# Mamba scan on one core: three drives as TensorE products with diagonals, a turned input step, and one gate operation

## Chip, cores and metric

The kernel runs on one core of one Trainium2 chip, as a single program. The metric is device time in microseconds (us) from launch to end. Before the change the median of three runs is 4033.63 us (4031.01 to 4035.01).

## What is computed

The program is a small network over 64 sequences of 256 steps: a convolutional tokenizer, a Mamba block, a mixture of four experts, an attention and a second mixture of eight. The change touches only the selective scan in the Mamba block. Cut to what matters:

```python
A = -jnp.exp(A_log)                                   # (256 channels, 16 states)
def step(h, inp):
    dt_t, B_t, C_t, u_t = inp
    dA = jnp.exp(dt_t[..., None] * A)                 # the decay
    h = dA * h + (dt_t * u_t)[..., None] * B_t[:, None, :]   # dt*u*B is the drive
    y = jnp.einsum('bds,bs->bd', h, C_t)
    return (h, y)
y = scan(step) + D_param * u
y = y * silu(z)                                       # the gate
out = einsum('ble,de->bld', y, out_proj_w)
```

Each of the 256 channels has 16 states; B and C depend on the time step and the state, not on the channel. All numbers are float32.

## The kernel before

`scan` (L773) works through 32 pairs of sequences. A pair is 2 x 248 = 496 time steps (PAIR), laid along the free dimension; the 256 channels are two halves (KH) of 128 partitions. HALF is 124 steps. For each pair every engine runs its own `pair(t, s)`, which goes over the 16 states, n = 0 to 15. A state goes through these steps:

- SP loads B and C of the state, broadcast to all partitions, into one of 8 buffers `bc` (`load_rates`, L840; `refill`, L846, waits until the state 8 earlier is weighed).
- The drive dtu * B (992 columns for both halves): VectorE (DVE) in `make_drive` (L980), from a copy of dtu in PSUM; for the states of POOL_DRIVES, 5, 10 and 15, GpSimd (POOL) makes it in its own `make_drive` (L1034) from dtu in SBUF, LEAD = 4 states ahead.
- The decay exp(dt * A): ScalarE (ACT) in `feed` (L936), one instruction for each half, into a single PSUM buffer per half. It waits until the scan of the state before has read the buffer.
- The scan itself: DVE in `run` (L989), one TENSOR_TENSOR_SCAN for each half. DVE issues the drive of state n + 1, then the scans of state n.
- The weighting with C: POOL in `weigh` (L1048). It may run at most 4 states (DEPTH) ahead of the sums.
- The sum over states: TensorE (PE) in `add_up` (L885), a product with the identity that accumulates in `y_ps`.

Between pairs: DVE gates the pair before after its third scan (`gate`, L1006, two operations, one for each half); PE then starts the next accumulation with D * u (L912), projects the gated pair (`project`, L893) and goes on with the sums; ACT copies the projection out (`keep_out`, L945) and, behind the feed of state LAST, copies the next pair's dtu to PSUM (`keep_dtu`, L928); POOL makes dtu = dt * u of the next pair behind state 8 (`step_times_input`, L1029); SP loads the next pair's inputs (`load`, L835) once the gate is done.

The order of work is the order of the code in each engine's `pair`; semaphores join the queues. Every engine's queue is in order, so a wait holds everything behind it.

## Time and profile before

| | us |
|---|---|
| median of the runs | 4033.63 |
| the profiled execution | 4039.98 |
| its span | 4038.0 |
| PE busy, whole span | 3182.6 (79%) |
| DVE busy, whole span | 3015.8 (75%) |
| POOL busy, whole span | 2331.2 (58%) |
| ACT busy, whole span | 1689.8 (42%) |

The span runs from the first to the last instruction. The scan lies between about 644 and 2264 us of it. Matmul records overlap, since matmuls are pipelined, so that a record is longer than the distance to the next one. A row of the timeline merges neighbouring instructions of one kind: "x2" with 2.25 us are two instructions that took 2.25 us together.

### The profile page before, as it was taken

What the parts mean: (1) busy time and instruction counts of PE and PEld (TensorE: products, weight loads), DVE (VectorE), ACT (ScalarE), POOL (GpSimd) and SP (SyncE); (2) the same over time, 40 slices, a digit from 0 to 9 for tenths busy, and PEclk for the clock granted to TensorE, in tenths of its full rate; (3) what the DMA queues carried; (4) which work ended last, traced back from release to release, by engine and by line L of the source; (5) the groups of instructions that cost most, each with busy time, mean ns of one, the idle gap of its engine ahead of it and who ended that gap; (6) DMA issues with size and microseconds to landing.
All of it is one profiled execution on the core that took longest, in us unless ns stands there. A gap on an engine that the chain in (4) does not pass through costs nothing. (4 is left out here: it accounts for less than half of the span.)

```text
span 4038.0 us, 62057 instructions
## 1 busy us (share of the span) xinstructions
PE 3182.6 (79%) x16690; PEld 1830.4 (45%) x16690; DVE 3015.8 (75%) x4154; ACT 1689.8 (42%) x3130; POOL 2331.2 (58%) x1398
## 2 busy tenths in 40 slices
PE   7778995677777777777767586699988996699999
PEld 3435552233233233333323375466566776355555
DVE  5657997999999999999999576644454346556555
ACT  1216674444444444444444233344434333244443
POOL 4535777898998998998889575222211003122222
PEclk8888897998998998998999776699988996799999
DMA  2114445555555555555555222110010112333332
GB/s 58 58 51 149 173 183 194 195 196 190 199 194 193 199 194 193 194 196 193 197 199 194 64 83 64 35 26 25 24 31 21 32 34 53 72 76 76 68 76 57
DMA packets 203467, 475.51 MB, mean 118 GB/s; under 512 B 52248, under 2 KB 119176, under 8 KB 195208
## 3 DMA queue, kind: packets, MB, share of 16 engines
q1 hardware_dynamic: 203400, 474.69, 36.7%
q8 instruction: 33, 0.54, 0.1%
q14 instruction: 34, 0.28, 0.0%
HBM read 390.79 MB, written 79.74 MB: 117 GB/s over the span
## 5 line engine op out<-in xcount | busy, mean ns | idle before, releaser
L1055 POOL TENSOR_TENSOR scan.part<-scan.state,scan.bc 128x992 f32<-128x992 f32 x512 | 1159.3, 2292 | 165.8 <-DVE scan.state L1003 81.5
L889 PE MATMUL scan.y_ps<-scan.part,keep.ident 128*128 128x496 f32 x2048 | 968.2, 609 | 271.4 <-POOL scan.part L1055 271.3
L942 ACT ACTIVATE scan.decay_ps<-scan.ins,scan.a_neg 128x494 f32<-128x494 f32 x1024 | 689.9, 676 | 870.1 <-DVE scan.state L1003 870.1
L1003 DVE TENSOR_TENSOR_SCAN scan.state<-scan.decay_ps,scan.drive 128x496 f32<-128x496 f32 x832 | 927.7, 1160 | 0.0
L889 PEld LDWEIGHTS scan.y_ps<-scan.part,keep.ident 128*128 128x128 f32 x2048 | 371.4, 195 | 845.8 <-POOL scan.part L1055 530.3
L986 DVE TENSOR_TENSOR scan.drive<-scan.dtu_ps,scan.bc 128x992 f32<-128x992 f32 x416 | 481.0, 1156 | 7.0 <-ACT scan.dtu_ps L934 7.0
L2498 POOL TENSOR_TENSOR moe2.accT<-moe2.accT,moe2.wy 128x256 f32<-128x256 f32 x217 | 157.5, 726 | 442.5 <-DVE moe2.wy L2465 442.5
L2454 DVE TENSOR_SCALAR moe2.hid<-moe2.hid_ps,moe2.b 128x256 f32<-128x256 f32 x496 | 217.2, 479 | 190.2 <-PE moe2.hid_ps L2371 190.2
L2422 ACT ACTIVATE moe2.hid<-moe2.hid_ps,moe2.b 128x256 f32<-128x256 f32 x496 | 208.3, 471 | 341.8 <-PE moe2.hid_ps L2371 341.8
L2371 PE MATMUL moe2.hid_ps<-moe2.now,moe2.w 64*128 64x256 f32 x1984 | 283.8, 405 | 6.4 <-ACT moe2.now L2435 6.4
L912 PE MATMUL scan.y_ps<-scan.ins,scan.d_diag 128*128 128x496 f32 x128 | 114.6, 1051 | 213.7 <-DVE scan.gated L1010 187.4
L2382 PE MATMUL moe2.y_ps<-moe2.hid,moe2.w 128*64 128x256 f32 x1984 | 270.9, 394 | 7.6 <-DVE moe2.hid L2454 7.6
L2371 PEld LDWEIGHTS moe2.hid_ps<-moe2.now,moe2.w 64*128 64x128 f32 x1984 | 172.6, 187 | 105.5 <-issue 90.5
L1045 POOL TENSOR_TENSOR scan.pdrive<-scan.dtu,scan.bc 128x992 f32<-128x992 f32 x96 | 220.1, 2292 | 0.0
L1003 DVE TENSOR_TENSOR_SCAN scan.state<-scan.decay_ps,scan.pdrive 128x496 f32<-128x496 f32 x192 | 216.0, 1161 | 0.0
L325 PE MATMUL tok.taps_ps<-tok.xt,tok.w 128*128 128x506 f32 (+1 forms) x320 | 174.8, 701 | 11.2 <-DMA tok.knobs<-tok_alpha 10.7
L2382 PEld LDWEIGHTS moe2.y_ps<-moe2.hid,moe2.w 128*64 128x64 f32 x1984 | 121.2, 137 | 126.9 <-issue 91.0
L1792 ACT ACTIVATE moe1.a_sb<-moe1.a_ps,moe1.b 128x256 f32<-128x256 f32 x248 | 104.1, 471 | 153.4 <-PE moe1.a_ps L1732 153.4
L609 PE MATMUL min.xs_ps<-min.x,min.taps 64*128 64x248 f32 x1024 | 138.7, 429 | 30.0 <-DVE min.half_b L699 17.0
L2260 POOL TENSOR_TENSOR attend.oldb<-attend.old,attend.bo 128x256 f32<-128x256 f32 x31 | 22.6, 728 | 237.8 <-DMA attend.old<-h 237.8
L912 PEld LDWEIGHTS scan.y_ps<-scan.ins,scan.d_diag 128*128 128x128 f32 x128 | 36.6, 314 | 270.7 <-issue 263.3
L609 PEld LDWEIGHTS min.xs_ps<-min.x,min.taps 64*128 64x128 f32 x1024 | 118.2, 220 | 62.7 <-issue 54.3
(275 smaller groups left out, 5230.2 us busy)
## 6 DMA issues: line engine op xcount, KB each, us to landing
scan.bc<-rates SPq DMA_DIRECT2D x512, 496.0 KB, 4.4
scan.ins<-spill SPq DMA_DIRECT2D x32, 1488.0 KB, 8.0
spill<-min.kept SPq DMA_DIRECT2D x32, 992.0 KB
moe2.gates<-spread SPq DMA_DIRECT2D x62, 512.0 KB, 6.2
spill<-min.steps SPq DMA_DIRECT2D x32, 496.0 KB, 2.9
tok.xt<-xT SPq DMA_DIRECT2D x16, 512.0 KB, 8.7
tokens<-tok.h SPq DMA_DIRECT2D x16, 248.0 KB
tokens<-tok.xn SPq DMA_DIRECT2D x16, 248.0 KB
```

What stands on the lines that cost most here:

```text
L325: last = pe.matmul(taps_ps[a][:, :].rearrange("p (b t) -> p b t", b=2)[:, :, 0:steps], w[:, j, :], xt[s][:, 2 * a:2 * a + 2, j:j + steps], ...
L609: last = pe.matmul(xs_ps[:, b, part(k)], taps[rows[b], j, k * P:(k + 1) * P], x[s][rows[b], j:j + L], start=(j == 0), stop=(j == CONV - 1) ...
L889: last = pe.matmul(y_ps[k][:, 0:PAIR], ident[:, :], part[n % DEPTH][:, k, :], start=False, stop=(n == STATES - 1))
L942: act.activation(decay[k][:, :, 1:L], dt[:, :, 1:L], ACT.Exp, scale=a_neg[:, k, n:n + 1]).then_inc(decay_ready, 1)
L986: dve.tensor_tensor(drive[n % DEPTH][:, :, :], dtu_ps[:, :, 0:PAIR], over_tiles(bc[n % RING][:, 0, :], KH), ALU.mult).then_inc(driven, 1)
L1003: dve.tensor_tensor_scan(state[n % DEPTH][:, k, :], decay_ps[k][:, 0:PAIR], source[:, k, :], 0.0, ALU.mult, ALU.add).then_inc(scanned, 1)
L1045: pool.tensor_tensor(pdrive[at % 2][:, :, :], dtu[s][:, :, :], over_tiles(bc[n % RING][:, 0, :], KH), ALU.mult).then_inc(pool_driven, 1)
L1055: pool.tensor_tensor(part[n % DEPTH][:, :, :], state[n % DEPTH][:, :, :], over_tiles(bc[n % RING][:, 1, :], KH), ALU.mult).then_inc(parted, 1)
L2371: last = pe.matmul(hid_ps[e % 2][a][:, k * COLS:(k + 1) * COLS], w1[rows[a], at:at + P], now[s][rows[a], :], start=True, stop=True, skip_g ...
L2382: last = pe.matmul(y_ps[e % 2][a * D:(a + 1) * D, 0:COLS], w2[:, e, k, :], hid[e % 2][k][:, a, :], start=(k == 0), stop=(k == KE - 1))
L2422: last = act.activation(hid[e % 2][k][:, 0, :], hid_ps[e % 2][0][:, k * COLS:(k + 1) * COLS], ACT.Relu, bias=b1[:, e, k:k + 1])
L2454: last = dve.tensor_scalar(hid[e % 2][k][:, 1, :], hid_ps[e % 2][1][:, k * COLS:(k + 1) * COLS], b1[:, e, k:k + 1], 0.0, ALU.add, ALU.max)
```

## The change

- Three states, 8, 11 and 14 (PE_DRIVES), get their drive from PE. The identity dtu[c, t] * B[t] = sum over t' of dtuT[t', c] * diag(B)[t', t] turns a drive of 496 steps into four blocks (BLOCKS) of 124 steps for each half: eight float32 products with 124 rows, 128 stationary and 124 moving columns, into `shared_ps`. POOL's states are 5, 7 and 15. DVE makes 10 drives a pair instead of 13.
- PE turns the next pair's dtu (`turn`, 4 transposes for each half) behind the last sum of a pair. ACT copies it to `dtuT` behind its feed of state 3 (`keep_turned`, two copies of 124 x 512).
- SP loads B of the three states as columns (`load_columns`, three DMAs a pair, 124 x 4 single elements each); ACT lays them as diagonals (`lay`, four 124 x 124 copies for each state with a scale per partition) behind its feeds of states 0, 1 and 9.
- The decay of these three states goes to an SBUF tile of its own, `decay_sb`. Its feed waits for the PE-driven state before, and the feed behind it waits for one state less than usual.
- `shared_ps` (two banks) holds in turn the turned dtu, the three drives and the projection. So PE's product for state 8 waits for ACT's copy of the projection (behind feed 5) and those for 11 and 14 wait for the scans of 8 and 11. The projection waits for `keep_turned` of the pair that runs.
- On PE the products stand behind the sums of states 1, 6 and 9 (BEHIND), and the projection stands ahead of D * u.
- The gate is one operation of 992 columns, with `gated` and `y_ps` as one tile each.
- LAST is 13 instead of 14, so `keep_dtu` stands behind feed 13. `keep_out` stands behind feed 5 instead of 6. The `bc` loads of the three states bring C only.

```diff
--- before.py
+++ after.py
@@ -780,12 +780,16 @@
 
     DEPTH = 4
     RING = 8
-    POOL_DRIVES = (5, 10, 15)
+    POOL_DRIVES = (5, 7, 15)
+    PE_DRIVES = (8, 11, 14)
+    BLOCKS = PAIR // HALF
     LEAD = 4
     EARLY = 3
-    DVE_DRIVES = [n for n in range(STATES) if n not in POOL_DRIVES]
-    NDVE, NPOOL = len(DVE_DRIVES), len(POOL_DRIVES)
+    DVE_DRIVES = [n for n in range(STATES) if n not in POOL_DRIVES + PE_DRIVES]
+    NDVE, NPOOL, NPE = len(DVE_DRIVES), len(POOL_DRIVES), len(PE_DRIVES)
     LAST = DVE_DRIVES[-1]
+    BEHIND = {1: 8, 6: 11, 9: 14}
+    LAID_BEHIND = {0: 0, 1: 1, 9: 2}
     with Scope(nc, "scan") as sc:
         slots, halves = range(SLOTS), range(KH)
         a_log, a_neg = sc.sb("a_log", [P, KH, STATES]), sc.sb("a_neg", [P, KH, STATES])
@@ -800,13 +804,18 @@
         pdrive = [sc.sb(f"pdrive{r}", [P, KH, PAIR]) for r in range(2)]
         state = [sc.sb(f"state{r}", [P, KH, PAIR]) for r in range(DEPTH)]
         part = [sc.sb(f"part{r}", [P, KH, PAIR]) for r in range(DEPTH)]
-        gated = [sc.sb(f"gated{k}", [P, PAIR]) for k in halves]
+        gated = sc.sb("gated", [P, KH, PAIR])
         out_sb = [sc.sb(f"out_sb{s}", [P, ROWS * D]) for s in slots]
...
-        y_ps = [sc.bank(f"y_ps{k}") for k in halves]
-        out_ps = sc.bank("out_ps")
+        decay_sb = [sc.sb(f"decay_sb{k}", [P, PAIR]) for k in halves]
+        kept_decay = [tile[:, :].rearrange("p (b t) -> p b t", b=2) for tile in decay_sb]
+        y_ps = sc.ctx.enter_context(nc.psum_tensor("scan.y_ps", [P, KH, 512], F32))
+        shared_ps = sc.ctx.enter_context(nc.psum_tensor("scan.shared_ps", [P, KH, 512], F32))
+        dtuT = sc.sb("dtuT", [P, KH, BLOCKS, P])
+        bT = [sc.sb(f"bT{s}", [P, NPE, BLOCKS]) for s in slots]
+        diag = [sc.sb(f"diag{j}", [P, BLOCKS, HALF]) for j in range(NPE)]
 
...
+        bT_in = [sc.sem(f"bT_in{s}") for s in slots]
+        laid, pe_driven, turned, turned_kept, seen, asked = (
+            sc.sem(n) for n in ("laid", "pe_driven", "turned", "turned_kept", "seen", "asked"))
 
...
+                def load_columns(t, s):
+
+                    for j, n in enumerate(PE_DRIVES):
+                        sp.dma_start(bT[s][0:HALF, j, :],
+                                     rates[bass.ds(number(t, s), 1), n, 0, :].rearrange("a (q t) -> t (a q)", t=HALF),
+                                     allow_slow_non_contiguous=True).then_inc(bT_in[s], 16)
+
                 def load_rates(t, s, n):
 
+                    if n in PE_DRIVES:
+                        sp.dma_start(bc[n % RING][:, 1, :],
+                                     rates[bass.ds(number(t, s), 1), n, 1, :].broadcast_to([P, PAIR])
+                                     ).then_inc(bc_in[n % RING], 16)
+                        return
                     sp.dma_start(bc[n % RING][:, :, :].rearrange("p x c -> p (x c)"),
                                  rates[bass.ds(number(t, s), 1), n:n + 1].rearrange("a n x c -> (a n) (x c)")
                                  .broadcast_to([P, 2 * PAIR])).then_inc(bc_in[n % RING], 16)
@@ -846,6 +870,8 @@
                 def refill(t, s, n):
 
...
@@ -861,9 +887,11 @@
                         refill(t, s, n)
                     if not is_job(t, s, 0):
 
-                        sp.wait_ge(gated_ready, number(t, s) * KH)
+                        sp.wait_ge(gated_ready, number(t, s))
+                        sp.sem_inc(asked, 1)
                         if not is_job(t, s, PAIRS - 1):
                             load(*job_after(t, s))
+                            load_columns(*job_after(t, s))
                         store(*job_before(t, s))
                     for n in range(EARLY + 2, STATES):
                         refill(t, s, n)
@@ -872,6 +900,8 @@
...
+                for s in slots:
+                    load_columns(0, s)
                 all_jobs(sp, PAIRS, pair)
...
@@ -886,36 +916,73 @@
 
                     pe.wait_ge(parted, number(t, s) * STATES + n + 1)
                     for k in halves:
-                        last = pe.matmul(y_ps[k][:, 0:PAIR], ident[:, :], part[n % DEPTH][:, k, :], start=False,
+                        last = pe.matmul(y_ps[:, k, 0:PAIR], ident[:, :], part[n % DEPTH][:, k, :], start=False,
                                          stop=(n == STATES - 1))
                     last.then_inc(summed, 1)
 
                 def project(t, s):
 
-                    pe.wait_ge(out_kept, number(t, s))
+                    if not is_job(t, s, PAIRS - 1):
+
+                        pe.wait_ge(turned_kept, (number(t, s) + 2) * KH)
+
+                    pe.sem_inc(seen, 1)
                     for half in range(2):
                         for b in range(2):
                             for k in halves:
                                 at = b * L + half * HALF
-                                last = pe.matmul(out_ps[0:HALF, (2 * half + b) * D:(2 * half + b + 1) * D],
-                                                 gated[k][:, at:at + HALF], half_out[:, k, :], start=(k == 0),
+                                last = pe.matmul(shared_ps[0:HALF, 0, (2 * half + b) * D:(2 * half + b + 1) * D],
+                                                 gated[:, k, at:at + HALF], half_out[:, k, :], start=(k == 0),
                                                  stop=(k == KH - 1))
                     last.then_inc(out_done, 1)
 
+                def turn(t, s, k):
+
+                    pe.wait_ge(dtu_ready, number(t, s) + 1)
+                    if not is_job(t, s, 0):
+                        pe.wait_ge(scanned, ((number(t, s) - 1) * STATES + PE_DRIVES[-1]) * KH + KH + k + 1)
+                    for q in range(BLOCKS):
+                        last = pe.transpose(shared_ps[0:HALF, k, q * P:(q + 1) * P],
+                                            dtu[s][:, k, q * HALF:(q + 1) * HALF], ident[:, :])
+                    last.then_inc(turned, 1)
+
+                def make_drive(t, s, n):
+
+                    j = PE_DRIVES.index(n)
+                    pe.wait_ge(laid, (number(t, s) * NPE + j + 1) * BLOCKS)
+                    if j == 0:
+                        pe.wait_ge(turned_kept, (number(t, s) + 1) * KH)
+                        pe.wait_ge(out_kept, number(t, s))
+                    else:
+                        pe.wait_ge(scanned, (number(t, s) * STATES + PE_DRIVES[j - 1] + 1) * KH + KH)
+
+                    pe.sem_inc(seen, 1)
+                    for k in halves:
+                        for q in range(BLOCKS):
+                            last = pe.matmul(shared_ps[:, k, q * HALF:(q + 1) * HALF], dtuT[0:HALF, k, q, :],
+                                             diag[j][0:HALF, q, :], start=True, stop=True)
+                        last.then_inc(pe_driven, 1)
+
                 def pair(t, s):
                     if not is_job(t, s, 0):
 
-                        pe.wait_ge(gated_ready, number(t, s) * KH)
+                        pe.wait_ge(gated_ready, number(t, s))
+                        project(*job_before(t, s))
                     pe.wait_ge(ins_in[s], t * 16 + 16)
                     for k in halves:
 
-                        pe.matmul(y_ps[k][:, 0:PAIR], d_diag[k][:, :], ins[s][:, U, k, :], start=True, stop=False)
-                    if not is_job(t, s, 0):
-                        project(*job_before(t, s))
+                        pe.matmul(y_ps[:, k, 0:PAIR], d_diag[k][:, :], ins[s][:, U, k, :], start=True, stop=False)
                     for n in range(STATES):
                         add_up(t, s, n)
+                        if n in BEHIND:
+                            make_drive(t, s, BEHIND[n])
+                    if not is_job(t, s, PAIRS - 1):
+                        for k in halves:
+                            turn(*job_after(t, s), k)
+                for k in halves:
+                    turn(0, 0, k)
                 all_jobs(pe, PAIRS, pair)
...
@@ -935,18 +1002,40 @@
 
                 def feed(t, s, n):
 
-                    count = number(t, s) * STATES + n
+                    if n in PE_DRIVES:
+                        j = PE_DRIVES.index(n)
+                        before = number(t, s) * STATES + PE_DRIVES[j - 1] - (STATES if j == 0 else 0)
+                        if j == 0 and is_job(t, s, 0):
+                            before = -1
+                    else:
+
+                        before = number(t, s) * STATES + n - (2 if n - 1 in PE_DRIVES else 1)
                     for k in halves:
                         dt = ins[s][:, DT, k, :].rearrange("p (b t) -> p b t", b=2)
-                        act.wait_ge(scanned, count * KH + k - KH + 1 + KH)
-                        act.activation(decay[k][:, :, 1:L], dt[:, :, 1:L], ACT.Exp,
+                        act.wait_ge(scanned, (before + 1) * KH + k + 1)
+                        act.activation((kept_decay if n in PE_DRIVES else decay)[k][:, :, 1:L], dt[:, :, 1:L], ACT.Exp,
                                        scale=a_neg[:, k, n:n + 1]).then_inc(decay_ready, 1)
+
+                def keep_turned(t, s, k):
+
+                    act.wait_ge(turned, number(t, s) * KH + k + 1)
+                    act.activation(dtuT[0:HALF, k, :, :], shared_ps[0:HALF, k, :].rearrange("t (q c) -> t q c", q=BLOCKS),
+                                   ACT.Copy).then_inc(turned_kept, 1)
+
+                def lay(t, s, j):
+
+                    act.wait_ge(bT_in[s], (t + 1) * 16 * NPE)
+                    if not is_job(t, s, 0):
+                        act.wait_ge(pe_driven, ((number(t, s) - 1) * NPE + j + 1) * KH)
+                    for q in range(BLOCKS):
+                        act.activation(diag[j][0:HALF, q, :], ident[0:HALF, 0:HALF], ACT.Copy,
+                                       scale=bT[s][0:HALF, j, q:q + 1]).then_inc(laid, 1)
 
                 def keep_out(t, s):
                     act.wait_ge(out_done, number(t, s) + 1)
 
                     act.wait_ge(out_sent[s], t * 16)
-                    act.activation(out_sb[s][0:HALF, :], out_ps[0:HALF, 0:ROWS * D], ACT.Copy).then_inc(out_kept, 1)
+                    act.activation(out_sb[s][0:HALF, :], shared_ps[0:HALF, 0, 0:ROWS * D], ACT.Copy).then_inc(out_kept, 1)
 
                 def pair(t, s):
                     act.wait_ge(ins_in[s], t * 16 + 16)
@@ -954,9 +1043,16 @@
                         feed(t, s, n)
                         if n == LAST and not is_job(t, s, PAIRS - 1):
                             keep_dtu(*job_after(t, s))
-                        if n == EARLY + 3 and not is_job(t, s, 0):
+                        if n in LAID_BEHIND:
+                            lay(t, s, LAID_BEHIND[n])
+                        if n == EARLY and not is_job(t, s, 0):
+                            for k in halves:
+                                keep_turned(t, s, k)
+                        if n == EARLY + 2 and not is_job(t, s, 0):
                             keep_out(*job_before(t, s))
                 keep_dtu(0, 0)
+                for k in halves:
+                    keep_turned(0, 0, k)
                 all_jobs(act, PAIRS, pair)
                 keep_out(TURNS - 1, 1)
 
...
@@ -979,7 +1076,7 @@
 
                 def make_drive(t, s, n):
 
-                    if n in POOL_DRIVES:
+                    if n not in DVE_DRIVES:
                         return
                     dve.wait_ge(dtu_kept, (number(t, s) + 1) * KH)
                     dve.wait_ge(bc_in[n % RING], laps(t, s, n))
@@ -992,6 +1089,9 @@
                         at = POOL_DRIVES.index(n)
                         dve.wait_ge(pool_driven, number(t, s) * NPOOL + at + 1)
                         source = pdrive[at % 2]
+                    elif n in PE_DRIVES:
+                        dve.wait_ge(pe_driven, (number(t, s) * NPE + PE_DRIVES.index(n) + 1) * KH)
+                        source = shared_ps
                     else:
                         dve.wait_ge(driven, number(t, s) * NDVE + DVE_DRIVES.index(n) + 1)
                         source = drive[n % DEPTH]
@@ -1000,15 +1100,15 @@
                         dve.wait_ge(parted, count - DEPTH + 1)
                     for k in halves:
                         dve.wait_ge(decay_ready, count * KH + k + 1)
-                        dve.tensor_tensor_scan(state[n % DEPTH][:, k, :], decay_ps[k][:, 0:PAIR], source[:, k, :], 0.0,
+                        factor = decay_sb[k] if n in PE_DRIVES else decay_ps[k]
+                        dve.tensor_tensor_scan(state[n % DEPTH][:, k, :], factor[:, 0:PAIR], source[:, k, 0:PAIR], 0.0,
                                                ALU.mult, ALU.add).then_inc(scanned, 1)
 
                 def gate(t, s):
                     dve.wait_ge(summed, (number(t, s) + 1) * STATES)
                     dve.wait_ge(out_done, number(t, s))
-                    for k in halves:
-                        dve.tensor_tensor(gated[k][:, :], ins[s][:, SZ, k, :], y_ps[k][:, 0:PAIR],
-                                          ALU.mult).then_inc(gated_ready, 1)
+                    dve.tensor_tensor(gated[:, :, :], ins[s][:, SZ, :, :], y_ps[:, :, 0:PAIR],
+                                      ALU.mult).then_inc(gated_ready, 1)
 
                 def pair(t, s):
                     for n in range(STATES):
```

## Rows read from the trace of the kernel before

**Rows 1.** Windows: length, each engine's busy time, PE's clock, DMA share, GB/s.

```profile
658.00:2258.00 1600.00, 1145.41 (x2668) 487.54 (x2668) 1596.00 (x1499) 726.72 (x1115) 1438.04 (x639) 0.91 0.56 193
```

**Rows 2.** Timeline, DVE: start us, length us, engine, line.

```profile
1207.54 1.16 DVE L986 TENSOR_TENSOR scan.drive<-scan.dtu_ps,scan.bc 128x992 f32<-128x992 f32 x1
...
1208.62 2.25 DVE L1003 TENSOR_TENSOR_SCAN scan.state<-scan.decay_ps,scan.drive 128x496 f32<-128x496 f32 x2
...
1210.80 1.16 DVE L986 TENSOR_TENSOR scan.drive<-scan.dtu_ps,scan.bc 128x992 f32<-128x992 f32 x1
...
1214.06 1.22 DVE L1010 TENSOR_TENSOR scan.gated<-scan.ins,scan.y_ps 128x496 f32<-128x496 f32 x2
...
1215.20 1.17 DVE L986 TENSOR_TENSOR scan.drive<-scan.dtu_ps,scan.bc 128x992 f32<-128x992 f32 x1
...
1264.10 1.22 DVE L1010 TENSOR_TENSOR scan.gated<-scan.ins,scan.y_ps 128x496 f32<-128x496 f32 x2
```

**Rows 3.** Timeline, ACT, behind the scans that start at 1246.71.

```profile
1246.71 4.41 DVE L1003 TENSOR_TENSOR_SCAN scan.state<-scan.decay_ps,scan.drive 128x496 f32<-128x496 f32 x4
...
1249.00 0.68 ACT L942 ACTIVATE scan.decay_ps<-scan.ins,scan.a_neg 128x494 f32<-128x494 f32 x1 [0.40 <-DVE scan.state L1003]
1249.61 1.07 ACT L934 ACTIVATE scan.dtu_ps<-scan.dtu 128x496 f32<-128x496 f32 x2
...
1250.62 1.25 ACT L942 ACTIVATE scan.decay_ps<-scan.ins,scan.a_neg 128x494 f32<-128x494 f32 x2
```

**Rows 4.** Groups by line, ACT: busy us, mean ns, idle before.

```profile
L2209 ACT ACTIVATE attend.v<-attend.v_ps 128x512 f32<-128x512 f32 x62 | 37.3, 602 | 81.2 <-PE attend.v_ps L2144 81.2
...
L1458 ACT ACTIVATE top1.col<-top1.col 128x124 f32<-128x124 f32 x1 | 0.3, 306 | 10.6 <-DVE top1.col L1493 10.6
```

**Rows 5.** Timeline, PE, after three gates.

```profile
718.42 1.84 PE L900 MATMUL scan.out_ps<-scan.half_out,scan.gated 128*124 128x64 f32 x16
...
1221.13 10.20 PE L889 MATMUL scan.y_ps<-scan.part,keep.ident 128*128 128x496 f32 x24
...
1265.44 3.67 PE L912 MATMUL scan.y_ps<-scan.ins,scan.d_diag 128*128 128x496 f32 x4 [6.60 <-DVE scan.gated L1010]
1268.91 3.41 PE L900 MATMUL scan.out_ps<-scan.half_out,scan.gated 128*124 128x64 f32 x16
1272.11 11.48 PE L889 MATMUL scan.y_ps<-scan.part,keep.ident 128*128 128x496 f32 x24
```

**Rows 6.** Timeline, PE, 128x128 products and transposes in the attention.

```profile
3201.83 2.05 PE L2166 MATMUL attend.o_ps<-attend.v,att.maps 128*128 128x128 f32 x16 [0.57 <-DVE attend.gated L2240]
...
3205.31 1.09 PE L2176 MATMUL attend.o_ps<-keep.ident,attend.o 128*128 128x128 f32 x8
```

**Rows 7.** Windows of 12 us after three gates in a row.

```profile
1165.30:1177.30 12.00, 11.93 (x37) 6.36 (x38) 12.00 (x12) 5.10 (x9) 9.67 (x6) 0.86 0.48 155
1215.30:1227.30 12.00, 11.89 (x35) 6.67 (x36) 12.00 (x12) 5.07 (x9) 7.90 (x4) 0.80 0.42 135
1265.30:1277.30 12.00, 11.86 (x30) 7.07 (x31) 12.00 (x13) 5.04 (x8) 5.66 (x3) 0.61 0.37 127
```

**Rows 8.** Timeline, POOL, behind state 11 of a pair.

```profile
1245.59 11.27 POOL L1055 TENSOR_TENSOR scan.part<-scan.state,scan.bc 128x992 f32<-128x992 f32 x5
```

**Rows 9.** Waits in the scan stage: who waited, for whom, us, times, longest.

```profile
POOL scan.part L1055 <- PE scan.y_ps L889: 80.2, 31, 4.6
```

**Rows 10.** Timeline, start of the stage.

```profile
648.91 0.45 SPq L836 DMA_DIRECT2D scan.ins<-spill  x1
...
659.40 2.26 DVE L1003 TENSOR_TENSOR_SCAN scan.state<-scan.decay_ps,scan.drive 128x496 f32<-128x496 f32 x2
```

**Rows 11.** DMA landing times of L836 (inputs), L832 (256 single elements), L842 (rates).

```profile
DMA to landing us min/median/max: 6.4/8.0/15.7
...
DMA to landing us min/median/max: 2.4/2.4/2.4
...
DMA to landing us min/median/max: 3.3/4.4/12.6
```

6 lines of the change are left out of this document (4 added, 2 removed).

## Prediction

> **What bounds the kernel now.** I read the busy time by windows first. In 1600 us of the scan stage DVE is busy 1596.00 us, POOL 1438.04, PE 1145.41 and ACT 726.72 [rows 1]. So the stage goes at DVE's pace, and the reader should see that POOL has only 10% left. Next came DVE's timeline [rows 2]. Two gates are 1264.10 - 1214.06 = 50.04 us apart, and this is one pair. A drive occupies DVE for 1208.62 - 1207.54 = 1.08 us, the two scans of a state for 1210.80 - 1208.62 = 2.18, the two gate operations for 1215.20 - 1214.06 = 1.14. A pair is 13 x (1.08 + 2.18) + 3 x 2.18 + 1.14 = 50.06, which is the 50.04 seen: nothing waits. What DVE sheds is therefore gained until another queue is late, and the rest of the working asks which one is.
>
> **DVE's own schedule after the change.** Three drives go, 3 x 1.08 = 3.24 us a pair, 103.7 us over 32 pairs. The single gate operation has the 992 columns of a drive and one PSUM and one SBUF input like it, so 1.08 instead of 1.14: 1.9 us in all (the bounds are 0 and the 0.06 a pair taken). The scans of the three states read the decay from SBUF and the drive from PSUM; before it is the reverse. No row shows that order. Its bounds are the same 1.09 for a scan and the 1.16 of a drive's record [rows 2], +0.07 x 6 x 32 = 13 us; I take no difference, since the operation and the kinds of its two sources are the same. A pair then takes 10 x 3.26 + 6 x 2.18 + 1.08 = 46.76 us. From the drive of state 1 at 0, the starts are: scans of state 2 at 7.60, gate 9.78, scans of 4 at 14.12, of 8 at 25.00, of 11 at 33.70, of 12 at 36.96, of 14 at 41.32, of 15 at 44.58.
>
> **ACT.** After scans that start at 1246.71, ACT's exponential for half 1 starts 2.29 later, the next instruction 0.61 behind it, the two dtu copies take 1.01 until the next exponential starts, and an exponential takes 0.68 [rows 3]. With LAST = 13 the copies stand between feed 13 and feed 14. Feed 13 for half 1 starts at 36.96 + 2.29 = 39.25, the copies at 39.86, feed 14 at 40.87, ready 41.55, with 0.1 for the signal 41.65. DVE wants it at 41.32, as it has no drive to make there. That is a new wait of 0.3 us in 31 pairs: 9.3 us. Before, the drive of the next pair's state 0 covers the same place. The diagonals are twelve small copies; the nearest row has 306 ns for 124 columns [rows 4], so 1.2 us for each state. Behind feeds 0, 1 and 9 a drive follows in DVE's order, and ACT idles over 1.3 us there: no cost. The two copies of the turned dtu have 0.60 each by the nearest row [rows 4]; behind feed 3 they start at 7.60 + 2.29 + 0.61 = 10.50 and end at about 11.6. ACT has time for them, but PE's projection now waits for them.
>
> **PE.** The gate ends at 9.78 + 1.16 = 10.94, and PE could start at 11.06; behind the turned copies it is 11.74. Prices: the projection 16 passes in 1.84 us, 1.65 to the next at the full clock; 3.2 at the low clock (1268.91 to 1272.11); D * u 3.46 at the low clock (1265.44 to 1268.91), half of it at the full one, 1.7; a sum (24 passes in 10.20 are six) 1.67 [rows 5]. The new product of 16 passes: the trace has 16 passes of 128 x 128 in 2.05 us [rows 6], which I take as 1.98 in a row of work; the bounds are the 1.65 of the projection and twice the row for the low clock, 4.1. Eight transposes took 1.09 us. Up to the product for state 11 PE does the projection, D * u, sums 0 to 6 and two products: 1.65 + 1.7 + 7 x 1.67 + 2 x 1.98 = 19.0 us, so 30.75 at the full clock. DVE wants it at 33.70, less 0.12 for the signal 33.6. For state 8 the same count ends at 20.4 against 25.00, and for state 14 at 37.8 against 41.3, so 11 has the least room. The wait of the first product for the copied projection ends at about 17.4 (feed 5, then 0.36), ahead of PE's arrival at 18.4.
>
> The clock takes this room. Three windows of 12 us after the gate, in consecutive pairs, have a mean clock of 0.86, 0.80 and 0.61 of 2.4 GHz [rows 7]. As it has two levels, 12 x (1 - c) x 2 gives 3.4, 4.8 and 9.4 us at 1.2 GHz. The record before the D * u products shows PE idle for 6.60 us [rows 5], and it starts low each time. Will the turning in the wait keep the clock up? After the change the last weighting of a pair ends near 51 to 53, its sum and the turning near 54 to 56, and the next projection starts at 46.76 + 11.74 = 58.5: 2.5 to 4.5 us of idle. I take it that PE still starts low. Each low microsecond does half a microsecond of work, so the product for 11 ends at 30.75 + half the low time: 32.5, 33.2, and with 9.4 us 35.45, 1.8 late. Taken in turns that is 0.6 us a pair, 18.6 us over 31 pairs.
>
> The Trainium skill says, in TensorE: Matmul & The Clock Gate (Part 4: PE-mode transpose), that the full clock does not engage for transposes as it does for products. By that rule the turning keeps nothing up and the 0.6 us stand; without it the first rival below comes true. No row of this trace isolates it.
>
> **POOL and the rates.** POOL's work stays at 20 operations a pair; five took 11.27 us, 2.25 each [rows 8], 45.0 of 46.76 us, so it is not the bound while its waits stay under 1.7 us or lie ahead of something late. It waits once a pair for the first sum behind the gate, 80.2 us in 31 times [rows 9]. After the change that sum ends between 16.8 and 21.3. From 21.4 POOL weighs states 4 and 5, waits for the sum of state 2, which the product for 8 holds back to 26.6, and has eight operations up to the weighting of 11, which ends at 26.6 + 18.0 = 44.6; the scans of 15 want it at 44.58. So even then it costs about nothing, and POOL reaches the same place of the next pair by 20. SP gets three more issues a pair, behind the load of the inputs, 36 us ahead of their use. 256 single elements landed in 2.4 us [rows 11]; in proportion the 1488 of a pair are under 14 us, and 20 us lie between a buffer's refill and its use: no cost. With all of it ahead of a refill and the margin gone it would be 5 us a pair.
>
> **Start and end of the stage.** The second pair's inputs are issued at 648.91 and land 15.7 us later, at 664.6 [rows 10, 11], behind eight loads of rates. The columns are issued behind them, so they land near 666. ACT's diagonal for state 8 waits for them ahead of feed 1, and the scans of state 1, at 659.40 before, start near 667.5: 8 us once. The end grows by 2 us, as POOL lags DVE more.
>
> **The sum.** 103.7 + 1.9 - 9.3 - 18.6 - 8 - 2 = 67.7 us. The profiled execution takes 4039.98 us (span 4038.0, about 2 around it); it becomes 3972.3. It lies 6.35 above the median of the runs, so the prediction for the median is 3966 us.
>
> **Rivals.** (1) PE is never late: the clock stays up, or is low for under 5.7 us each time. For it: two of the three pairs seen have so short a low time [rows 7], and the idle shrinks. The 18.6 us come back: 3947 us. If the wait of ACT proves covered too, 3938. (2) Every pair has the long low time, 9.4 us, since the many small passes of projection and products now stand first: 1.8 x 31 = 56 instead of 18.6, 4003 us. Against it: one pair in three. A product of 2.6 instead of 1.98 us does much the same, (2 x 0.6) a pair. (3) Slower: PE is the bound, its place the product for state 11 behind seven sums. The other terms save 86.3 us, so it decides from 86.3 / 31 = 2.8 us of lateness, an end at 36.4, a low time of 11.3 us. That is above the longest seen. With 14 us the product ends at 37.75, 4.15 late, 129 us in all: 4076. For it: the clock can fall a second time between the short products, which this trace cannot show. (4) The drives from PE do not relieve DVE, as the scans with swapped sources run at half pace: 6 x 1.09 more a pair, +209 us; against it, the drive reads PSUM and SBUF without such a price.
>
> **Numbers.** A mean difference below 0.2% (8 us) cannot be told from no change. Forecast (some pairs late, 3955 to 3985) 0.50; rival 1 0.23; rival 2 0.14; a loss that leaves the time within 0.2% 0.03; rival 3 0.07; rival 4 0.02; other slow cases 0.01. Faster 0.87, same 0.03, slower 0.10. The range 3938 to 4003 takes in rivals 1 and 2 and leaves 0.15 out.
>
> **What would show it.** DVE idle ahead of the scan of state 14 by 0.3 us for ACT's exponential; idle ahead of the scan of state 11 for PE in some pairs and not in others, following the low clock after the gate; a gap of 8 us before the second state of the stage. The gates 47.1 to 47.7 us apart, on the mean. Wrong if the gates are over 49 us apart, if POOL is busy without a gap and DVE waits for its weightings, or if the scan records of the three states are longer than 1.16 us.

## The result and the profile after

The changed kernel takes 3969.76 us (median of 4 runs, 3965.97 to 3971.69), the kernel before beside it 4032.36 (4 runs). The ratio is 0.9843, interval 0.9826 to 0.986: 62.6 us or 1.6% faster, 4 us from the predicted 3966 and inside its range. The profiled execution took 3968.03 us. Within it the stage, from the first dtu operation to the memset that opens the next stage, went from 1616.46 to 1555.01 us, 61.4 shorter, and that is the gain of the medians. The two spans differ by more, 71.7 us. The other 10.3 lie outside the stage, where the code is the same: the part behind it took 1771.1 us in the trace before and 1763.2 to 1768.3 in the traces of all the other runs.

The same window view as [rows 1], now over 1545 us of the stage (length, then busy time of PE, PE's weight loads, DVE, ACT and POOL, then clock, DMA share, GB/s):

```profile
655.00:2200.00 1545.00, 1321.15 (x4469) 726.26 (x4468) 1497.57 (x1373) 846.80 (x1562) 1439.14 (x639) 0.91 0.55 184
```

DVE was idle for 4 us of 1600 before [rows 1]; now it is for 47 us of 1545. PE rose from 72% to 86%. Who waited for whom in the stage (total us, times, longest), the waits of DVE and the longer ones around them:

```profile
PE scan.shared_ps L934 <- ACT scan.dtuT L1022: 113.6, 31, 6.1
...
POOL scan.part L1155 <- PE scan.y_ps L919: 63.2, 59, 3.7
...
DVE scan.drive L1083 <- DMA scan.bc<-rates: 15.1, 19, 2.2
...
ACT scan.diag L1031 <- DMA scan.bT<-rates: 10.7, 1, 10.7
DVE scan.state L1104 <- ACT scan.decay_ps L1016: 9.7, 1, 9.7
DVE scan.state L1104 <- ACT scan.decay_sb L1016: 7.0, 31, 0.3
DVE scan.gated L1110 <- PE scan.y_ps L919: 6.2, 1, 6.2
DVE scan.state L1104 <- PE scan.shared_ps L962: 5.2, 17, 0.5
```

Of the 6.2 us ahead of one gate, at the end of the stage, 4.6 were there before. The other four DVE lines are losses of the change: 37.0 us as shown. A shown wait understates the stall by 0.08 us, since a record of DVE lasts 1.16 us and, where nothing waits, the next one starts 1.08 us behind its start, so that the two overlap. Measured from start to start, against the same places in pairs without a wait, the losses are:

| Loss | shown, times | from start to start | predicted |
|---|---|---|---|
| rates of state 13 late | 15.1 in 19 | 17.5 | 0 |
| exponential of state 14 | 7.0 in 31 | 9.5 | 9.3 |
| drive from PE for state 11 | 5.2 in 17 | 7.1 | 18.6 |
| diagonals at the start | 9.7 in 1 | 9.8 | 8 |
| end of the stage | 6.2 for 4.6 | 1.6 | 2 |
| sum | | 45.5 | 37.9 |

The work that DVE sheds was predicted as 103.7 + 1.9 = 105.6; less 45.5 that is 60.1, and 61.4 are seen.

The timeline of DVE shows two of the losses in one pair, the drive of state 13 and the scans of 14 (start, length, in brackets the idle before and its releaser):

```profile
1197.63 1.16 DVE L1110 TENSOR_TENSOR scan.gated<-scan.ins,scan.y_ps 128x992 f32<-128x992 f32 x1
...
1222.59 1.16 DVE L1104 TENSOR_TENSOR_SCAN scan.state<-scan.decay_sb,scan.shared_ps 128x496 f32<-128x496 f32 x1
1224.01 1.19 DVE L1083 TENSOR_TENSOR scan.drive<-scan.dtu_ps,scan.bc 128x992 f32<-128x992 f32 x1 [0.26 <-DMA scan.bc<-rates]
1225.12 4.42 DVE L1104 TENSOR_TENSOR_SCAN scan.state<-scan.decay_ps,scan.drive 128x496 f32<-128x496 f32 x4
1229.76 2.26 DVE L1104 TENSOR_TENSOR_SCAN scan.state<-scan.decay_sb,scan.shared_ps 128x496 f32<-128x496 f32 x2 [0.23 <-ACT scan.decay_sb L1016]
...
1244.99 1.16 DVE L1110 TENSOR_TENSOR scan.gated<-scan.ins,scan.y_ps 128x992 f32<-128x992 f32 x1
```

The gates, 50.04 apart before [rows 2], are 47.84 apart on the mean, a little over the 47.1 to 47.7 that the prediction named, and 46.98 at the least, near the 46.76 of the working and the 0.3 of the exponential. Why the rates are late stands in SyncE's queue:

```profile
1210.16 0.33 SPq L866 DMA_DIRECT2D scan.bc<-rates  x1
1210.77 0.33 SPq L848 DMA_DIRECT2D scan.ins<-spill  x1
1211.30 7.14 SPq L855 DMA_DIRECT2D scan.bT<-rates  x3
1218.62 0.59 SPq L882 DMA_DIRECT2D mixed<-scan.out_sb  x1
1219.54 0.36 SPq L866 DMA_DIRECT2D scan.bc<-rates  x1
```

The last row is the refill with the rates of state 13. The three column loads ahead of it, of 1.9 KB each, hold the queue for 7.14 us; taken singly they last 0.28, 5.4 to 6.7 and 0.7 to 0.8 us in the 30 pairs that have them. The refill goes out at 1219.54, and its rates release DVE at 1224.01.

PE in the same pair, to be read against [rows 5]:

```profile
1194.24 1.04 PE L945 MATMUL scan.shared_ps<-keep.ident,scan.dtu 128*124 128x128 f32 x8
1199.57 3.54 PE L934 MATMUL scan.shared_ps<-scan.half_out,scan.gated 128*124 128x64 f32 x16 [4.29 <-ACT scan.dtuT L1022]
...
1219.09 1.95 PE L962 MATMUL scan.shared_ps<-scan.diag,scan.dtuT 124*128 124x124 f32 x16
...
1243.27 1.04 PE L945 MATMUL scan.shared_ps<-keep.ident,scan.dtu 128*124 128x128 f32 x8
1246.92 1.92 PE L934 MATMUL scan.shared_ps<-scan.half_out,scan.gated 128*124 128x64 f32 x16 [2.62 <-ACT scan.dtuT L1022]
```

The projection starts 1.94 us behind the gate's start in both pairs. In the first it follows 4.29 us of idle and takes 3.54 us, at the low clock; in the second it follows 2.62 and takes 1.92, at the full one. Of 31 pairs that second one is the only one at the full clock. In the others the low time, counted from the projection to the end of the product for state 11, is 3.4 to 7.2 us by the records of the granted clock; the mean over all 31 is 6.05.

### The profile page after: what moved, and what is told of

The parts are those of the page before. It is cut to its first block and busy times, and to the rows that moved or that the text cites. A ratio compares the mean times of both kernels' runs of the same rounds, so it can differ in the third digit from the quotient of the medians.

```text
span 3966.3 us, 67189 instructions
## 1 busy us (share of the span) xinstructions
PE 3347.7 (84%) x18482; PEld 2061.3 (52%) x18482; DVE 2918.9 (74%) x4028; ACT 1809.9 (46%) x3578; POOL 2332.6 (59%) x1398
## 5 line engine op out<-in xcount | busy, mean ns | idle before, releaser
L1155 POOL TENSOR_TENSOR scan.part<-scan.state,scan.bc 128x992 f32<-128x992 f32 x512 | 1158.8, 2294 | 80.4 <-PE scan.y_ps L919 63.2
L919 PE MATMUL scan.y_ps<-scan.part,keep.ident 128*128 128x496 f32 x2048 | 939.6, 604 | 106.5 <-POOL scan.part L1155 106.4
L1016 ACT ACTIVATE scan.decay_ps<-scan.ins,scan.a_neg 128x494 f32<-128x494 f32 x832 | 553.3, 672 | 674.5 <-DVE scan.state L1104 674.4
L1104 DVE TENSOR_TENSOR_SCAN scan.state<-scan.decay_ps,scan.drive 128x496 f32<-128x496 f32 x640 | 713.0, 1166 | 9.7 <-ACT scan.decay_ps L1016 9.7
L919 PEld LDWEIGHTS scan.y_ps<-scan.part,keep.ident 128*128 128x128 f32 x2048 | 383.7, 197 | 605.2 <-issue 357.7
L1083 DVE TENSOR_TENSOR scan.drive<-scan.dtu_ps,scan.bc 128x992 f32<-128x992 f32 x320 | 373.5, 1168 | 22.3 <-DMA scan.bc<-rates 15.1
L1104 DVE TENSOR_TENSOR_SCAN scan.state<-scan.decay_sb,scan.shared_ps 128x496 f32<-128x496 f32 x192 | 216.8, 1170 | 12.4 <-ACT scan.decay_sb L1016 7.0
L962 PEld LDWEIGHTS scan.shared_ps<-scan.diag,scan.dtuT 124*128 124x128 f32 x1536 | 187.3, 192 | 45.1 <-issue 45.1
L934 PE MATMUL scan.shared_ps<-scan.half_out,scan.gated 128*124 128x64 f32 x512 | 105.4, 395 | 114.9 <-ACT scan.dtuT L1022 113.6
L962 PE MATMUL scan.shared_ps<-scan.diag,scan.dtuT 124*128 124x124 f32 x1536 | 187.5, 275 | 0.7 <-issue 0.7
L325 PE MATMUL tok.taps_ps<-tok.xt,tok.w 128*128 128x506 f32 (+1 forms) x320 | 173.3, 696 | 11.0 <-DMA tok.knobs<-tok_alpha 10.6
L934 PEld LDWEIGHTS scan.shared_ps<-scan.half_out,scan.gated 128*124 128x124 f32 x512 | 100.4, 303 | 122.2 <-issue 122.2
```

The costliest lines, as they stand in the source:

```text
L919: last = pe.matmul(y_ps[:, k, 0:PAIR], ident[:, :], part[n % DEPTH][:, k, :], start=False, stop=(n == STATES - 1))
L934: last = pe.matmul(shared_ps[0:HALF, 0, (2 * half + b) * D:(2 * half + b + 1) * D], gated[:, k, at:at + HALF], half_out[:, k, :], start=(k ...
L962: last = pe.matmul(shared_ps[:, k, q * HALF:(q + 1) * HALF], dtuT[0:HALF, k, q, :], diag[j][0:HALF, q, :], start=True, stop=True)
L1016: act.activation((kept_decay if n in PE_DRIVES else decay)[k][:, :, 1:L], dt[:, :, 1:L], ACT.Exp, scale=a_neg[:, k, n:n + 1]).then_inc(dec ...
L1083: dve.tensor_tensor(drive[n % DEPTH][:, :, :], dtu_ps[:, :, 0:PAIR], over_tiles(bc[n % RING][:, 0, :], KH), ALU.mult).then_inc(driven, 1)
L1104: dve.tensor_tensor_scan(state[n % DEPTH][:, k, :], factor[:, 0:PAIR], source[:, k, 0:PAIR], 0.0, ALU.mult, ALU.add).then_inc(scanned, 1)
```

## The experiments

Three runs take one loss away each (1, 2, 3), two are on the clock (4, 5), three on the column loads (6, 7, 8), then come the gate alone (9) and a version with everything that helped (10). Runs 4 to 8 were made once each. The four runs of the changed kernel lie within 5.7 us, so that a few microseconds between single runs mean nothing.

**1. Columns behind the refill of state 6.**

```
   load(*job_after(t, s))
-  load_columns(*job_after(t, s))
   ...
   refill(t, s, n)
+  if n == 6 and not is_job(t, s, 0) and not is_job(t, s, PAIRS - 1): load_columns(*job_after(t, s))
```

> Against the changed kernel (median 3969.8 us): the three column DMAs of the next pair are issued behind the refill of state 6 instead of right behind the load of the next inputs. Theory A (SP's order: the three issues take about 7 us and hold the refill of state 5, so DVE waits for the rates of state 13): DVE's wait for the rates goes from 15.1 us of idle in 19 times to under 1, the gates come 0.5 to 0.6 us closer, the time falls by 17 us, to about 3953. Rival B (the small packets slow the DMA engines wherever they stand): the traffic is the same, so a wait for rates of some 10 to 15 us stays, perhaps at another state, and the time stays at 3965 to 3970. If SP's issues then take about 2 us for the three instead of 7, it was the queue behind the large input load that held SP; if still 7, it is the element descriptors themselves.

3951.68 us (median of 4 runs, 3950.49 to 3954.77), ratio 0.9798 (0.9781 to 0.9814), 18 us less than the change. DVE's wait for rates is gone, and the gates are 47.21 apart. SyncE and DVE around it:

```profile
1206.26 0.34 SPq L866 DMA_DIRECT2D scan.bc<-rates  x1
...
1209.65 6.23 SPq L855 DMA_DIRECT2D scan.bT<-rates  x3
...
1217.21 1.17 DVE L1084 TENSOR_TENSOR scan.drive<-scan.dtu_ps,scan.bc 128x992 f32<-128x992 f32 x1
```

The first row is the refill with the rates of state 13, the last the drive that uses them: 10.95 us lie between. The median landing of a load of rates is 4.3 us in the changed kernel, but this one goes out 1.6 us behind the load of the next inputs, 1488 KB, and lands after 8.3 (the landing of this one load):

```profile
DMA to landing us min/median/max: 8.3/8.3/8.3
```

So the real margin is 2.7 us (2.8 on the mean of 30 pairs). In the changed kernel the refill goes out 7.3 us later on the mean, but behind inputs that have landed, and takes 4.3 us. Its rates are there 3.2 us later, which is more than the margin, by 0.4 us on these means; DVE lost 17.5 us over 31 pairs, 0.6 each. The hold itself is still there in this run, 6.23 us, but nothing urgent stands behind it.

**2. The first columns ahead of everything at the start.** The columns of the first pair are issued ahead of the eight loads of rates, those of the second behind its inputs.

```
+  load_columns(0, 0)
   for n in range(RING): load_rates(0, 0, n)
   load(0, 1)
-  for s in slots: load_columns(0, s)
+  load_columns(0, 1)
```

> Against the changed kernel: the columns of the first pair are issued ahead of the eight loads of rates, those of the second pair behind the second inputs. Theory: the one wait of 9.7 us of DVE for ACT's exponential of state 1 (ACT stood before the first diagonal, 10.7 us, for the columns) goes wholly; the stage is 9.8 us shorter, 3960. Rival: the inputs or the first rates come later instead, by the time that the small packets take (up to some 7 us), and half of the gain or more is lost.

3965.67 us (median of 4 runs, 3961.9 to 3965.85), ratio 0.9828 (0.9811 to 0.9844): 4 us less, not 10. The waits:

```profile
DVE scan.drive L1083 <- DMA scan.bc<-rates: 27.6, 23, 8.9
```

The 9.7 us before the second state is gone, but the first drive now waits 8.9 us for its rates, which stand behind the hold, where it waited 6.9 us for the first dtu in the changed kernel. From the first dtu operation to the first gate the trace is 7.2 us shorter, and the pairs behind it are 1.4 longer in sum. Most of the stall at the start went, and a part came back as a wait for rates. SyncE at the start, first in the changed kernel and then in this run, shows what the hold depends on:

```profile
642.03 4.20 SPq L866 DMA_DIRECT2D scan.bc<-rates  x8
...
646.75 18.75 SPq L855 DMA_DIRECT2D scan.bT<-rates  x6
...
642.38 0.47 SPq L848 DMA_DIRECT2D scan.ins<-spill  x1
642.89 6.43 SPq L855 DMA_DIRECT2D scan.bT<-rates  x3
```

With ten loads of inputs and rates in flight ahead of it the second column load alone takes 14.7 us to issue, with the one load of inputs in flight 4.4. Experiment 8 comes back to this.

**3. The copies of the next dtu behind feed 14 instead of 13.**

```
-  if n == LAST and not is_job(t, s, PAIRS - 1):
+  if n == PE_DRIVES[-1] and not is_job(t, s, PAIRS - 1):
       keep_dtu(*job_after(t, s))
```

> Against the changed kernel: ACT copies the next pair's dtu to PSUM behind its feed of state 14 instead of 13. Theory: DVE's 31 waits for the exponential of state 14 (7.0 us of idle; with the 0.08 us by which neighbouring records overlap, 9.5 us of time) go, and none comes, since the copies end near 42.1 and the drive that reads them starts at 43.5 of a pair: 9 us less, 3960 to 3961. Rival: the time freed at state 14 is taken again by the next late one (PE's product of the next pair or the rates), and under 4 us come.

3960.76 us (median of 4 runs, 3958.99 to 3962.48), ratio 0.982 (0.9803 to 0.9836): 9 us less, as expected, and DVE has no wait for that exponential in any pair. This shows the term of the sum and its mechanism.

**4. Each transpose five times.** The wait of PE ahead of the gate is filled with transposes; their output is the same.

```
-  for q in range(BLOCKS):
+  for q in list(range(BLOCKS)) * 5:
       last = pe.transpose(...)
```

> Against the changed kernel: each transpose of the input step is issued five times, 40 instead of 8 transposes a pair, about 4.8 us in PE's wait for the gate, with the same results. Theory from the page on the transposes: they do not keep the clock up, the low time behind the gate stays at 5.5 to 6.8 us in nearly every pair and PE's products for 11 end where they did. Rival: they count like products; PE is idle for under 1.5 us before most projections, the clock stays at its upper level in most pairs, the low time goes to 0 there, and the product for state 11 ends 3.3 us earlier, 20.3 us behind the gate's start instead of 23.7; DVE's 17 waits for it go (7 us less).

3949.42 us (one run), some 20 less. PE and the clock over 12 us behind two gates in a row:

```profile
1189.39 4.53 PE L945 MATMUL scan.shared_ps<-keep.ident,scan.dtu 128*124 128x128 f32 x40
1194.70 1.92 PE L934 MATMUL scan.shared_ps<-scan.half_out,scan.gated 128*124 128x64 f32 x16 [0.78 <-ACT scan.dtuT L1022]
...
1193.70:1205.70 12.00, 11.22 (x52) 7.05 (x51) 12.00 (x12) 6.88 (x12) 12.00 (x7) 1.00 0.43 132
1240.70:1252.70 12.00, 11.28 (x51) 7.24 (x52) 12.00 (x12) 6.78 (x12) 11.83 (x6) 1.00 0.44 148
```

The changed kernel's rows for the first of these two stretches and the next:

```profile
1198.90:1210.90 12.00, 11.33 (x45) 8.10 (x46) 12.00 (x12) 6.77 (x12) 10.26 (x6) 0.75 0.31 106
1246.20:1258.20 12.00, 11.28 (x51) 7.24 (x52) 12.00 (x12) 6.78 (x12) 12.00 (x6) 1.00 0.34 109
```

Over 31 pairs the low time behind the gate falls from 6.05 to 0.88 us on the mean and is nothing in 25 of them. The projection takes 1.92 us, and the product for state 11 ends 20.7 to 22.5 us behind the gate in all but three pairs. DVE waits for PE 0.7 us in 2 pairs instead of 5.2 in 17, and for the rates 3.3 in 6 instead of 15.1 in 19. From start to start that is 17.5 + 7.1 = 24.6 us before and 4.0 + 8 x 0.08 = 4.6 now: 20 us, what the run gained. The larger part is the lesson: POOL's weightings of the first states wait for PE's sums, the refills wait for POOL, and so a slow PE had used up part of the margin of the rates. The traces bear this path out. POOL's waits for PE's sums fall from 63.2 us in 59 times to 16.0 in 14, the refill ahead of the input load goes out 11.3 us behind the gate instead of 12.9, and the one with the rates of state 13 at 20.9 instead of 22.4, all on the mean, with the hold unchanged.

**5. The same filling with products.** As a control the turning is done by float32 products with the identity, twice over (32 passes a pair), and not by transposes.

```
-  for q in range(BLOCKS):
-      last = pe.transpose(shared_ps[...], dtu[...], ident[:, :])
+  for q in list(range(BLOCKS)) * 2:
+      last = pe.matmul(shared_ps[...], dtu[...], ident[:, :], start=True, stop=True)
```

> Against the changed kernel: the input step is turned by ordinary float32 products with the identity, twice, 32 passes or some 4 us in the wait for the gate, in place of 8 transposes. If the five-fold transposes kept the clock up because they fill the wait as any PE work does, this gives the same: mean low time behind the gate near 1 us instead of 6, gates 47.1 to 47.2 us apart, 3950. If transposes had kept it up by something of their own, the low time here differs from theirs by over 2 us.

3946.29 us (one run). Low time 1.98 us on the mean, gates 47.19 apart (47.15 with the transposes), DVE waits for PE 1.0 us in 3 pairs. Transposes and products both hold the clock up here. The fillings are not of equal length: PE is idle for 1.54 us ahead of the projection with the products and for 1.11 with the transposes, both on the mean, so the difference of 1.1 us in low time does not tell the two kinds apart. They are two kinds: in the trace a float32 product of this size leaves two records (32 a pair here), a transpose one (40 in run 4).

**6. The columns loaded twice.** The second set goes into a tile that nobody reads.

```
   load_columns(*job_after(t, s))
+  load_columns(*job_after(t, s), bT_more)
```

> Against the changed kernel: the column DMAs are issued twice, the second time into a tile that nobody reads. Theory (SP is held by them): SP's hold grows from 7 to 13 to 14 us in each pair, the refill of state 5 comes 6.5 us later, and DVE's drive of state 13, now 0.5 us late on the mean, is late by 6 to 7 us in every pair: gates 53 to 54 us apart, 4120 to 4170. Rival (the hold was the queue behind the input load, paid once): the second three cost SP under 2 us and the time rises by under 60 us.

4050.74 us (one run), 81 more, between the two expectations. SyncE:

```profile
1239.67 6.98 SPq L856 DMA_DIRECT2D scan.bT<-rates  x3
1246.75 2.64 SPq L856 DMA_DIRECT2D scan.bT_more<-rates  x3
```

The second three cost 2.6 us and not 7. The gates are 50.47 apart, 2.63 more than in the changed kernel: behind the point where the margin ends, each microsecond in SyncE's queue is one of the pair. The hold is thus not a price per load, and the rival's idea of a hold that is paid once stands, though the second three cost more than the 2 us that it allowed.

**7. The three column loads apart, behind the refills of 6, 8 and 10.**

```
   refill(t, s, n)
+  if n in (6, 8, 10) and not is_job(t, s, 0) and not is_job(t, s, PAIRS - 1):
+      load_columns(*job_after(t, s), [(n - 6) // 2])
```

> Edit: the three column loads of a pair are no longer issued back to back: one behind the refill of state 6, one behind that of state 8, one behind that of state 10 (some 5 us apart). Open is why the second of three issues takes 5 to 6 us. Theory A, an issue is long only because another column load is still being handled when it starts: each of the three then shows about 0.3 to 0.7 us in the row of SyncE's queue, and DVE has no wait for rates; 3951 us, as with all three behind the refill of 6. Rival B, a column load costs SyncE its 2.3 us (7 over 3) or more wherever it stands: three issues of 2 us or more, and the time still about 3951, since each has some 20 us before anyone needs what is queued behind it.

3950.93 us (one run), as in 1; no wait for rates. SyncE:

```profile
1209.05 0.30 SPq L855 DMA_DIRECT2D scan.bT<-rates  x1
1210.76 4.20 SPq L866 DMA_DIRECT2D scan.bc<-rates  x2
1215.16 0.28 SPq L855 DMA_DIRECT2D scan.bT<-rates  x1
1217.52 2.58 SPq L866 DMA_DIRECT2D scan.bc<-rates  x2
1220.30 0.28 SPq L855 DMA_DIRECT2D scan.bT<-rates  x1
```

Each column load is issued in 0.3 us, as theory A said. But theory A missed that the refill behind the first one now is long: of the 4.20 us some 3.6 are its own issue. It is no other column load that has to follow; it is whatever comes next.

**8. The columns of state 8 alone.** The diagonals of 11 and 14 are laid from state 8's columns, so their drives hold other values; the work of ScalarE and PE is the same.

```
-  for j, n in enumerate(PE_DRIVES):
+  for j, n in [(0, PE_DRIVES[0])]:
```

> Edit: of the three column loads of a pair only that of state 8 is issued, in its old place right behind the input load; the diagonals of 11 and 14 are laid from state 8's columns too, so the output differs from the reference's. ScalarE and PE do the same work. Theory A, the first issue is short and what is long is a second column load behind it: SyncE is free again 0.3 us after it, the refill of state 13's rates goes out about 7 us earlier, DVE has no wait for rates, 3968 - 17.5 = about 3951 us. Rival C, whatever SyncE issues next waits for the column load to be handled: then the store or the refill behind it shows 5 us in its row, rates are still late in several pairs, and the time is between 3955 and 3965 us.

3951.95 us (one run); DVE waits 1.4 us in 3 pairs for rates. SyncE:

```profile
1204.87 0.33 SPq L848 DMA_DIRECT2D scan.ins<-spill  x1
1205.40 0.28 SPq L855 DMA_DIRECT2D scan.bT<-rates  x1
1205.87 5.58 SPq L882 DMA_DIRECT2D mixed<-scan.out_sb  x1
1211.77 0.36 SPq L866 DMA_DIRECT2D scan.bc<-rates  x1
```

The store, 0.3 us elsewhere, takes 5.58 us behind the single column load. That is rival C's row, with theory A's time: the refill now leaves 6.4 us behind the first column load's issue instead of 8.2, and these 1.9 us are enough for nearly all pairs. So the first column load of a pair holds up the issue behind it until 5 to 7 us after the start of its own, and the next ones add 0.7 to 0.9 each. In run 7 the effect weakens: the refill behind the second column load takes 0.99 us in the pair shown and that behind the third 0.34.

The landings in the traces say more. The issue behind the first column load of a group ends when the transfers ahead of that column load have nearly landed, wherever it stands. Counted in us from the start of the column load's issue:

| Place of the column load | last landing ahead | end of the next issue |
|---|---|---|
| start of the stage, changed kernel (10 loads in flight) | 15.4 | 15.1 |
| start, run 2, second group | 12.1 | 10.6 |
| start, run 2, first group | 5.9 | 4.8 |
| pairs, changed kernel (median of 30) | 6.9 | 6.1 |
| run 1 (median of 30) | 5.6 | 5.4 |
| run 7, first and second load (medians of 30) | 5.6, 4.1 | 5.3, 3.5 |

Behind the third load of run 7 the next issue starts 4.0 us later, when the transfers ahead have landed or nearly so, and takes 0.34 us.

So the hold lasts as long as something is in flight ahead in the queue, in the changed kernel the 1488 KB of the inputs above all, and is no length of the column load's own. This reading comes from comparing places in the traces: no run was made for it, and what in the queue works this way stays open.

**9. The single gate operation alone, in the kernel before.**

```
-  for k in halves:
-      dve.tensor_tensor(gated[k][:, :], ins[s][:, SZ, k, :], y_ps[k][:, 0:PAIR], ALU.mult)
+  dve.tensor_tensor(gated[:, :, :], ins[s][:, SZ, :, :], y_ps[:, :, 0:PAIR], ALU.mult)
   ...
```

The tiles and the counts of the waits for the gate follow this edit.

> Against the kernel before: only the gate is one operation of 992 columns, with gated and y_ps as one tile each. Theory: 1.08 instead of 1.14 us in DVE's queue, the gates 49.98 instead of 50.04 us apart, 1.9 us in all, which the runs cannot tell from nothing. Rival: PE and the projection start otherwise and the change is over 5 us either way.

4032.65 us (median of 10 runs) against 4034.55 (13 runs), ratio 0.9995 (0.9986 to 1.0005). The time cannot be told from no change, as an edit of 1.9 us must be. The trace can tell it: the gates are 49.97 us apart instead of 50.04.

**10. Four edits together:** columns behind the refill of 6, the dtu copies behind feed 14, the transposes five times, and in the first pair the diagonals of 8 and 11 laid behind feeds 4 and 5 instead of 0 and 1.

```
+  FIRST_LAID = {4: 0, 5: 1, 9: 2}
   ...
-  if n in LAID_BEHIND:
-      lay(t, s, LAID_BEHIND[n])
+  if n in (FIRST_LAID if is_job(t, s, 0) else LAID_BEHIND):
+      lay(t, s, (FIRST_LAID if is_job(t, s, 0) else LAID_BEHIND)[n])
```

> Four edits of the changed kernel together: column DMAs behind the refill of state 6, dtu copied behind feed 14, each transpose five times, and in the first pair alone the diagonals of states 8 and 11 laid behind feeds 4 and 5. Theory: the parts add, since each takes away a different wait of DVE: 17 (rates) + 9 (exponential of 14) + 6 (PE's product for 11, clock kept up) + 9 (first pair) = 41 us below 3969.8, so 3929, and the gates stand 46.8 us apart, which is DVE's own work of 46.76. Rival: POOL with 45.0 us of work a pair becomes the bound or the rates are late in another place, and the gates stay over 47.1 apart, over 3938.

3932.18 us (median of 4 runs, 3929.3 to 3933.51), ratio 0.9746 (0.973 to 0.9762): 102 us below the kernel before, which ran beside it at 4034.55, and 37.6 below the change. Two gates, and DVE's waits in the stage from the first scans on:

```profile
1226.32 1.16 DVE L1112 TENSOR_TENSOR scan.gated<-scan.ins,scan.y_ps 128x992 f32<-128x992 f32 x1
1272.97 1.16 DVE L1112 TENSOR_TENSOR scan.gated<-scan.ins,scan.y_ps 128x992 f32<-128x992 f32 x1
```

```profile
DVE scan.gated L1112 <- PE scan.y_ps L921: 5.0, 1, 5.0
DVE scan.state L1106 <- ACT scan.decay_ps L1018: 4.0, 1, 4.0
DVE scan.state L1106 <- PE scan.shared_ps L964: 0.7, 2, 0.3
```

The gates are 46.65 apart in 28 of 30 full pairs: DVE's own work again sets the pace, as before the change. The four losses of 17.5, 9.5, 7.1 and 9.8 have shrunk to 0, 0, 0.9 and 4.1, by 38.9, close to the 37.6 of the medians. Taken singly the edits gave 18, 9 and 20, and these overlap: the rates' wait is ended by the place of the columns or, for the most part, by the clock. The 4 us at the start are a new cost of this version, the fivefold turning and its copies ahead of the first pair.

## Why the prediction came out as it did

- **The drives and the gate operation: right.** A pair with no wait left takes 46.65 us (experiment 10), against the 46.76 worked out. The gate operation takes 1.08 instead of 1.14.
- **The scans with swapped sources: right to take no difference.** Their records have 1170 ns on the mean, those of the others 1166 and 1167. The prediction set 1.16 us as its sign of being wrong here, which all three kinds exceed by so little that it means nothing.
- **ACT's exponential: right.** 0.3 us in 31 pairs, 9.5 us, and 9 us came back when the copies were moved.
- **The rates: this step failed.** It said "20 us lie between a buffer's refill and its use: no cost". For state 13, whose refill stands behind the input load, it is 11 us, of which 8.3 are the flight, so the margin is 2.7. The trace before had it: there the refill goes out at 1227.88, lands after 8.2 us, and the drive that needs it starts at 1242.37.

```profile
1227.88 16.02 SPq L842 DMA_DIRECT2D scan.bc<-rates  x6
...
1242.37 1.15 DVE L986 TENSOR_TENSOR scan.drive<-scan.dtu_ps,scan.bc 128x992 f32<-128x992 f32 x1
```

The first of these six loads is that refill. And the prediction costed the landing of the column loads but not what they do to the queue in which they are issued: 7 us a pair. It also followed PE's lateness only to the product for state 11 and to POOL, and not through POOL to the refills, which is most of what experiment 4 gained back. The cost was 17.5 us, put at nothing. The sentence after it, "With all of it ahead of a refill and the margin gone it would be 5 us a pair", came near the mechanism; that the columns stand ahead of that refill could have been read from the code.
- **The product for state 11: right in kind, too big by 11.5 us.** Predicted 18.6 us, measured 7.1. In the working the product ends at 30.75, which is 20.97 behind the gate, plus half the low time, and DVE wants it 23.82 behind the gate, so it is late from 5.7 us of low time. In the trace it ends at 20.79 plus half the low time, and the scan follows 0.14 us behind the end of its last pass where PE is late. The scans of 11 stand 23.86 behind the gate where nothing waits, so the product is late from 5.9 us. The point was right, and the product itself was priced a little high, 1.98 us for 1.78. The step that failed is "12 x (1 - c) x 2 gives 3.4, 4.8 and 9.4 us [...] Taken in turns that is 0.6 us a pair". The mean of these three, 5.9, is near the 6.05 measured, but only what lies over 5.7 costs, so the spread decides and not the mean. In the kernel before the low time did come in turns of three for most of the stage, near 3.4, 6 and 10.5 in the 12 us from the gate's start. After the change it is never over 7.2 us, so the 17 pairs that are late are late by 0.4 us, and the mean over all pairs is 0.23. The turned copies ahead of the projection were placed rightly: it starts 1.94 us behind the gate's start, for 1.96.
- **The clock: right that PE would mostly start low, wrong in one of the reasons.** The prediction used two reasons. That some idle would be left is borne out, 3.66 us on the mean ahead of the projection, with low time in 30 of 31 pairs. The other was the rule of the Trainium skill, TensorE: Matmul & The Clock Gate (Part 4: PE-mode transpose). By that rule the fivefold turning could not have brought the clock up. It did: 25 of 31 pairs have no low time, and products in the same place did no better (0.88 and 1.98 us on the mean). In this kernel the measurement decides against the rule: with the single turning there are 3.66 us of idle and low time in 30 of 31 pairs, with the fivefold one 1.11 us of idle and low time in 6.
- **Start and end: right.** 9.8 for 8, and 1.6 for 2.
- **The sum** of 67.7 against 61.4 in the stage: the missed 17.5 was partly made good by 11.5 that PE's lateness did not cost. That two errors of opposite sign nearly met is luck, and the forecast time is nearer than its steps deserve.
- **The rivals.** Rival 1 (PE never late) did not occur, but experiments 4 and 10 are that case, made on purpose. Rivals 2 and 3 would have needed low times of 9.4 and 11.3 us in every pair, and the longest is 7.2; the product, which rival 2 put at up to 2.6 us, takes 1.78. Rival 4 fell with the scan records.
